# First stage of a one-core attention and expert kernel: which queue loads the k and v weights, when ScalarE loads its table, and in how many parts the q weight is split

**Profiler page.** The page is one execution under the profiler, slowest core; times in us unless marked ns, Lnnn a source line. Parts: engine busy times, 40 slices in busy tenths (PEclk is TensorE's granted clock), DMA queues, the critical chain, the costliest instruction groups (busy, mean ns, idle before and its releaser), DMA issues.

```text
span 869.4 us, 15425 instructions
## 1 busy us (share of the span) xinstructions
PE 767.0 (88%) x4432; PEld 669.8 (77%) x4433; DVE 562.8 (65%) x1542; ACT 456.1 (52%) x701; POOL 372.7 (43%) x427
## 2 busy tenths in 40 slices
PE   4698899989989998998999899897678898999983
PEld 3597788878779887887878888786467787888872
DVE  4766855875795686668478558768865743444453
ACT  3476736744753874485386367565444343444430
POOL 5413541364256236335615633513772622333453
PEclk9799999989999998999999999999899999999997
DMA  8001101110211111011121101342631323222564
GB/s 243 2 1 60 41 10 54 37 39 19 72 29 43 54 37 53 25 53 30 36 60 39 45 18 28 100 119 86 209 103 44 97 62 116 65 72 67 154 220 157
DMA packets 47144, 60.86 MB, mean 70 GB/s; under 512 B 10266, under 2 KB 35794, under 8 KB 47104
## 3 DMA queue, kind: packets, MB, share of 16 engines
q1 hardware_dynamic: 34736, 39.69, 15.7%
q0 software_dynamic: 4896, 12.35, 4.0%
q10 hardware_dynamic: 7472, 8.32, 3.1%
HBM read 43.35 MB, written 17.87 MB: 70 GB/s over the span
## 4 chain that ended last, share of the span: by engine, by line
PE 47%; DVE 19%; issue 13%; ACT 8%; POOL 5%; DMA 5%; SPq 2%; DVEq 0%; ACTq 0%; POOLq 0%
PE ps L1577 15%; PE ps L1675 8%; PE ps L1663 4%; DVE qs L1245 4%; PE ps L1648 3%; PE ps L1649 3%; PE ps L1664 3%; DVE prob L1174 3%; PE ps L1850 2%; PE ps L1851 2%; PE ps L1852 2%; PE ps L1836 2%; ACT prob L894 2%; POOL gated_rows L780 1%; PE ps L1665 1%
## 5 line engine op out<-in xcount | busy, mean ns | idle before, releaser
L694 POOL TENSOR_TENSOR ot<-ring,recip 64x376 f32<-64x376 f32 x128 | 131.8, 1030 | 256.0 <-DMA recip<-sum_reciprocals 249.7
L889 ACT ACTIVATE prob<-ps 128x1488 f32<-128x1488 f32 x64 | 90.4, 1412 | 120.8 <-PE ps L1649 120.6
L1663 PE MATMUL ps<-prob,vo 128*128 128x376 f32 x256 | 106.8, 499 | 11.4 <-DVE ring L1159 11.0
L1648 PE MATMUL ps<-qs,kh 128*128 128x376 f32 (+2 forms) x384 | 108.6, 308 | 5.1 <-ACT prob L889 5.1
L1649 PE MATMUL ps<-qs,kl 128*128 128x376 f32 (+2 forms) x384 | 99.6, 295 | 0.0
L894 ACT ACTIVATE prob<-prob 128x1488 f32<-128x1488 f32 x64 | 92.5, 1446 | 1.9
L1245 DVE TENSOR_TENSOR qs<-ps,qs 64x376 fp32r<-64x376 f32 x128 | 70.0, 547 | 20.7 <-ACT qs L862 18.2
L1850 PE MATMUL ps<-ew,fhh 128*128 x216 | 67.0, 310 | 13.6 <-DVE fhl L1503 10.8
L1172 DVE TENSOR_TENSOR prob<-prob,causal 128x256 f32<-128x256 f32 x64 | 37.2, 582 | 63.3 <-ACT prob L894 63.3
L1577 PE MATMUL ps<-ew,fxh 128*128 x216 | 74.8, 428 | 3.0 <-issue 2.0
L1648 PEld LDWEIGHTS ps<-qs,kh 128*128 128x128 f32 x384 | 72.7, 189 | 5.9 <-DVE qs L1245 2.9
(11 more groups left out here) (245 smaller groups left out, 1972.0 us busy)
## 6 DMA issues: line engine op xcount, KB each, us to landing
recip<-sum_reciprocals SPq DMA_DIRECT2D x124, 94.0 KB, 2.7
xt_rows<-expert_rows SPq DMA_DIRECT2D x54, 129.0 KB, 2.1
x_sb<-x SPq DMA_DIRECT2D x7, 512.0 KB
ew<-w_in ACTq DMA_DIRECT2D x4, 512.0 KB, 4.4
ew<-w_out ACTq DMA_DIRECT2D x4, 512.0 KB, 5.3
ew<-w_in SPq DMA_DIRECT2D x4, 512.0 KB, 5.2
ew<-w_out SPq DMA_DIRECT2D x4, 512.0 KB, 6.4
sums<-ring SPq DMA_DIRECT2D x124, 1.5 KB
```

The lines of the kernel that those rows point to most:

```text
L694: last = g.tensor_tensor(ot[rows, p, :], ring[rows, slot, half, :], recip[rows, slot, :], ALU.mult)
L889: s.activation(buf.rearrange("p (r c) -> p r c", r=3), ps[:, S_BANK:S_BANK + 3, 0:REG], ACT.Tanh, scale=SCALE / SOFTCAP).then_inc(capped, 1)
L1648: t_.matmul(dst, kh[:, g, cols], qs[:, half, j, kt * P:QW], start=True, stop=False)
L1663: t_.matmul(dst[:, 0:QW], vo[:, 0, g, :], r[:, 0:W0], start=True, stop=False)
```

**Old kernel.**

| what | value |
|---|---|
| time, median of 3 runs | 870.9 us (868.85 to 875.5) |
| the profiled execution's own time | 871.23 us |
| its span | 869.4 us |
| mean granted TensorE clock | 0.958 |
| busy: TensorE matmul, VectorE, ScalarE, GpSimd | 88%, 65%, 52%, 43% |
| chain that ended last: TensorE, VectorE, issue, ScalarE | 47%, 19%, 13%, 8% |
| TensorE busy in the first of 40 slices (21.7 us each) | four tenths |
| DMA in that slice | 243 GB/s |

**Task.**

```python
x = einsum('btki,oik->bto', xb, conv_w) + conv_b + xb.mean(axis=2)   # xb: pairs of frames
h = layernorm(x) * ln_gamma + ln_beta
xn = layernorm(h)
q = xn @ Wq.T; k = xn @ Wk.T; v = xn @ Wv.T
h = h + attention(q, k, v) @ Wo.T
h = h + experts(layernorm(h))
```

**Modification.** The k and v loads are issued by SyncE behind the three vectors (bias, gamma, beta) and ahead of the q load; before, ScalarE issued them after a wait for the third x tile. ScalarE, after it issues the convolution weight's load, copies one element as soon as GpSimd has cleared that element. The low part of the q weight is made in two instructions, each for half of the columns of both chunks; for the first sequence, query projections 0 to 3 wait for the first half, and those from 4 on for the second.

```diff
@@ -258,6 +258,7 @@
         pad_rows = sb(keep, "pad_rows", [P, ROW])
         tick_dve = sb(keep, "tick_dve", [1, 1])
         tick_pool = sb(keep, "tick_pool", [1, 1])
+        tick_act = sb(keep, "tick_act", [1, 1])
         eps_c = sb(keep, "eps_c", [P, TT])
 
 
@@ -459,6 +460,10 @@
                 sp.dma_start(x_sb[0:rows, t, :], x[0, t * P:t * P + rows, :]).then_inc(x_first[t], 16)
             for src, dst in ((conv_b, bias2), (gamma, gamma_b), (beta, beta_b)):
                 sp.dma_start(dst[:, :], src.partition_broadcast(P)).then_inc(consts_in, 16)
+            for i, w in enumerate((wk, wv)):
+                at = ST_KV + i * 2 * KV * HD
+                sp.dma_start(stage[:, at:at + 2 * KV * HD].rearrange("p (c o) -> p c o", c=2),
+                             w.rearrange("(c p) o -> p c o", p=P)).then_inc(weights_in[1], 16)
             sp.dma_start(stage[:, ST_Q:ST_KV].rearrange("p (c o) -> p c o", c=2),
                          wq.rearrange("(c p) o -> p c o", p=P)).then_inc(weights_in[3], 16)
             sp.dma_start(wo_sb[:, :, :], wo.rearrange("(c p) o -> p c o", p=P)).then_inc(weights_in[2], 16)
@@ -816,11 +821,8 @@
 
             act.dma_start(stage[:, ST_CONV:ST_Q].rearrange("p (c o) -> p c o", c=4),
                           conv_w.rearrange("(c p) o -> p c o", p=P)).then_inc(weights_in[0], 16)
-            act.wait_ge(x_first[TT - 1], 16)
-            for i, w in enumerate((wk, wv)):
-                at = ST_KV + i * 2 * KV * HD
-                act.dma_start(stage[:, at:at + 2 * KV * HD].rearrange("p (c o) -> p c o", c=2),
-                              w.rearrange("(c p) o -> p c o", p=P)).then_inc(weights_in[1], 16)
+            act.wait_ge(ticked, 1)
+            s.activation(tick_act[:, :], tick_pool[:, :], F)
 
             def hi(tn, name, dst, width, src=None):
 
@@ -878,7 +880,7 @@
                 for p in range(PAIRS):
                     n = b * PAIRS + p
                     if p == 0 and isinstance(b, int) and b == 0:
-                        act.wait_ge(split_lo, 3)
+                        act.wait_ge(split_lo, 4)
                     if p == 1:
                         for j in range(EARLY_Q, PAIRS):
                             q_hi(tn, j)
@@ -1233,8 +1235,10 @@
             first_xn(2)
             v.memset(tick_dve[:, :], 0.0).then_inc(z_ready, 1)
             xnt_lo(first, 3)
-            split_low(wql[:, :, :].rearrange("p c o -> p (c o)"), stage[:, ST_Q:ST_KV],
-                      wqh[:, :, :].rearrange("p c o -> p (c o)"), 3)
+            staged_q = stage[:, ST_Q:ST_KV].rearrange("p (c o) -> p c o", c=2)
+            for part in range(2):
+                cols = slice(part * HEADS * HD // 2, (part + 1) * HEADS * HD // 2)
+                split_low(wql[:, :, cols], staged_q[:, :, cols], wqh[:, :, cols], 3)
             dve.wait_ge(consts, 3)
             dve.wait_ge(kv_clear, 2)
 
@@ -1621,6 +1625,8 @@
                 if isinstance(b, int) and b == 0:
                     pe.wait_ge(split_lo, 3)
                 for j in range(EARLY_Q):
+                    if isinstance(b, int) and b == 0 and j == PAIRS // 2:
+                        pe.wait_ge(split_lo, 4)
                     project_query(tn, j)
                     if j in LATE_PAIRS and not (isinstance(b, int) and b == 0):
                         pair = LATE_PAIRS[j]
```

**Forecast.** The prediction took the v weight's landing, then its copy and split ahead of the norms, to bound the first stage; ending that split at 14.0 instead of 18.26 us saves 4.2 us, giving 866.5 us, range 863.0 to 870.0.

**After the run.** The kernel now needs 0.51% less time.

The kernel took 873.6 us before and takes 869.0 us after the change (medians of 20 runs each). The ratio is 0.9949 with a 95% interval of 0.9928 to 0.997, which is 2.6 to 6.3 us less. The profiled execution took 868.32 us against 871.23 before, its span 866.6 us against 869.4, both at a mean granted TensorE clock of 0.958.

A forecast was written before the change was run, and what follows sets the result against it.

The forecast's parts named there:

- two waits at the start: First stage: ScalarE's table load starts only at 8.52 us; v lands near 15.9 us, holding VectorE's split until 18.26 us.
- Halving the split of q gives nothing: First stage: the 2.28 us split runs beside the key projection and ScalarE's key copies, which end later; gain nothing.
- The saving passes to the end: After the first stage: the norms are a serial chain, so the gain reaches the first projections and the kernel's end.
- The size of the stage's gain, 4.2 us: First stage: the split of k and v ends at 14.0 us against 18.26, 5 us less if transfers overlap.
- The step behind the vectors: SyncE's queue: k and v, 0.5 MB, take 1.3 us at 390 GB/s after the last vector, landing at 11.7 us.
- the landing of the vectors: SyncE's queue: the last vector lands at 2.99 + 7.4 = 10.4 us, with k and v following it.
- The strongest way to the other side, q landing after 22 us: First stage: loads queue at 111 to 153 GB/s, ScalarE copies late q ahead of the normed rows; then 873 us.

**Why the prediction was right, and where its sum was off.**

The main cause of the measured outcome is where the k and v loads stand. Before, ScalarE issued them at 7.5 to 8.5 us, after the third x tile, when SyncE had already queued 2 MB of q and output weights; v landed at 15.9 us. Issued by SyncE at 3.5 to 4.5 us, ahead of q, v lands at 12.8 us. Whether an equally early issue by ScalarE would do the same was not tried. VectorE's split of k and v stands ahead of the first layer norm in its program, so the norms, the first projections and the first attention all moved by the same 3.0 us. The measure of that is ScalarE's first tanh over the attention scores. With the loads moved alone it started at 41.6 us, as with the whole change (41.65), against 44.67 before. The same wait still bounds the changed kernel: with VectorE's split of k and v moved behind the norms, the first tanh came at 38.8 us.

The forecast was 866.5 us from 870.9, a gain of 4.4 us and half a per cent; measured were 869.0 from 873.6, a gain of 4.6. Point by point:

- *Of two waits at the start, ScalarE's late table load and the v weight's landing, the second is the worse and sets the gain.* Right. With the copy that loads the table added alone, the first copy of x came 0.7 us earlier and the first tanh at 44.7 us, unchanged. The late table load delayed the convolution, but VectorE, with all of that work done, still stood 2.90 us for the copy of k and v. The copy is not even needed for an early table: with the loads moved alone the table was loaded at 1.32 us. The first wait stands close behind the second, though: with the table load as late as before, the first tile's convolution ended at 15.91 us, and the first norm now starts at 15.18. An estimated 0.7 of the 3.0 us therefore needs the early table too; no run shows this by itself.
- *Halving the split of q gives nothing.* Right: done alone it left the distance from that split to the first tanh at 14.3 us, against 14.4. It does make VectorE's work longer, 3.99 us for 2.28, in a place where the key copies give it room.
- *The saving passes to the end.* Right: 3.02 us at the first tanh, 3.47 at the last, 2.8 in the span of the two profiled executions, which had the same mean clock.
- *The size of the stage's gain, 4.2 us.* This term was too large: it measured 3.0. The prediction had the vectors land at 10.4 us as before and k and v 1.3 us behind them, at 11.7. The vectors landed at 11.3 and v at 12.8 us. The step behind the vectors was sized well (1.5 us for 0.5 MB); what was off is the landing of the vectors, which was taken over from the one trace before. That landing scatters: the last vector took 7.4 us from issue to landing before and with the table's copy alone, 7.9 with the split of q halved alone, and 8.3, 8.2 and 7.8 in the three kernels with k and v behind it. Whether the loads behind it make it later or it was the scatter, these runs do not decide. A further 0.14 us is the split itself, 1.37 us instead of 1.23; GpSimd's sums ran until 14.18 us, beside its start, where before they had ended 2.8 us ahead of it.
- *The strongest way to the other side, q landing after 22 us.* It did not come: q landed at about 15.5 us, and its copy was done at 17.5 us, 8 us ahead of the normed rows.

So the closeness of 4.4 and 4.6 us is partly luck. The stage gives 3.0 us, which lies inside the interval of 2.6 to 6.3 us. The 1.6 us between 3.0 and the difference of the medians are not shown to come from the change, and their cause stays open. In the two profiled executions the distance changes by more than that after the first stage (from 3.0 to 5.9 us and back to 3.1), where one of them has a lower granted clock than the other. But the mean clock of the runs does not account for the 1.6 us: it is 0.955 in 20 runs after and in 14 runs of the kernel before.

**What to carry to other kernels.**

A wait that looks large is worth only what ends after the others: here starting a table load of 1.28 us 7 us earlier was worth nothing by itself, because an in-order engine further on waited for a transfer that ended later still. Once that transfer is moved, the next wait counts, so look how close it stands. When a load's landing sets a stage, look both at the queue position of the load and at the place of its consumer in the in-order program of the engine: moving the load gave 3.0 us, and moving the consumer behind the work that does not need it gave another 2.8, of which about 0.5 came from vectors that landed earlier in that run. The profile's chain names one releaser at each step; compare it with what the program waits for: here it named the 24th matmul of the convolution, where the norm needs only the twelfth. For a change of a few microseconds in one stage, measure the start of the first instruction behind the stage, which scatters by tenths, rather than the whole time, which scatters by several microseconds.

**What the runs showed of the hardware that was not expected.**

ScalarE's table load did not wait with the instruction that needs it. With the loads moved alone it ran at 1.32 us while the copy behind it waited until 4.80. It was late, at 8.52 and 8.88 us, in two kernels where ScalarE's wait for the third x tile and two DMA issues stood ahead of it in the program.

VectorE's split of q and GpSimd's add beside it took turns. The view of the split's line in the changed kernel gives the shortest, median and longest of the two halves in ns:

```profile
L1018 DVE TENSOR_TENSOR wql<-prob,wqh x2: 1212/2033/2854, 27.3 to 28.4; 128x1024 fp32r<-128x1024 f32 x2
```

The first half takes 1.21 us and the second, of the same shape, 2.85 us: GpSimd's add, recorded from 27.36 us on, runs to 30.21 us, and the second half ends 1.1 us after that. In the kernel before, one whole split took 2.28 us and the add beside it 3.92. The Trainium skill, "SBUF — State Buffer", section "Who interferes with whom", states that a VectorE instruction with two inputs in SBUF contends with a GpSimd instruction that reads SBUF, as an exclusive lock. The trace agrees. Before, the add ended 1.68 us after the whole split (34.27 against 32.59); after the change it ended 1.69 us after the first half (30.21 against 28.52). Both engines are done at about the same time in either form, 3.96 us after the split's start before and 3.99 after. Only the order of the turns differs: cutting the instruction gave GpSimd a gap to step into.

The DMA rate is not even in the start. In the changed kernel it falls to 111 to 228 GB/s for five slices of 0.75 us, from about 5.2 to 9 us, between 395 ahead of them and 320 to 433 behind. The last x tile and the three vectors (1 KB each, copied to 128 partitions) are under way then, and k, v and q are issued. The kernel before has the same dip, 111 to 239 GB/s, though its k and v are issued only from 7.49 us on. That the vectors' form is the cause was not tried.
